# The first head pair of the global attention: token half 0 is brought into the preceding MLP, and its chunks among the row steps of half 1

**Profile.** The page is one execution under the profiler, slowest core; times in us unless marked ns, Lnnn a source line. Parts: engine busy times, 40 slices in busy tenths (PEclk is TensorE's granted clock), DMA queues, the critical chain, the costliest instruction groups (busy, mean ns, idle before and its releaser), DMA issues.

```text
span 3156.9 us, 58561 instructions
## 1 busy us (share of the span) xinstructions
PE 2795.0 (89%) x19008; PEld 1665.5 (53%) x19136; DVE 2046.9 (65%) x4307; ACT 2006.4 (64%) x5037; POOL 1219.4 (39%) x1228
## 2 busy tenths in 40 slices
PE   6996999899898799989989879998998987999898
PEld 4663444467566344446656534445665653444565
DVE  7765666477676566657767556665767755666675
ACT  5764666577676466657767646666766764665676
POOL 3331454433332244453343225554324313455432
PEclk8997999899899799999999979998998998999999
DMA  3000111000000011100000001110000001110000
GB/s 109 1 1 20 36 35 33 2 1 2 32 1 1 20 36 35 33 2 1 2 32 1 1 20 36 35 33 2 1 1 32 1 1 33 38 35 19 1 1 8
DMA packets 41277, 58.28 MB, mean 18 GB/s; under 512 B 9168, under 2 KB 30288, under 8 KB 40784
## 3 DMA queue, kind: packets, MB, share of 16 engines
q1 hardware_dynamic: 41040, 55.21, 5.6%
HBM read 53.09 MB, written 2.10 MB: 17 GB/s over the span
## 4 chain that ended last, share of the span: by engine, by line
PE 68%; ACT 12%; DVE 11%; issue 6%; POOL 1%; SPq 0%; DVEq 0%; DMA 0%; ACTq 0%; POOLq 0%
PE psum L632 7%; PE psum L611 6%; PE psum L583 5%; ACT psum L816 5%; PE psum L441 4%; PE psum L613 4%; PE psum L408 4%; PE psum L561 3%; PE psum L423 3%; DVE lsq L1211 3%; PE psum L381 3%; PE psum L492 3%; PE psum L355 3%; PE psum L356 2%; PE psum L357 2%
## 5 line engine op out<-in xcount | busy, mean ns | idle before, releaser
L919 ACT ACTIVATE aprobs<-psum,acol 128x512 f32<-128x512 f32 (+3 forms) x768 | 405.8, 577 | 377.1 <-PE psum L616 287.4
L1211 DVE CUSTOM_DVE_ANT_0 lsq<-psum,arow 128x512 f32<-128x512 f32 (+3 forms) x768 | 397.1, 554 | 273.9 <-PE psum L587 149.4
L310 POOL TENSOR_TENSOR acc<-acc,aprobs 128x512 f32<-128x512 f32 (+3 forms) x512 | 449.0, 900 | 282.7 <-ACT aprobs L919 282.3
L270 POOL TENSOR_TENSOR rot<-rot,tsin 128x512 f32<-128x512 f32 x256 | 327.8, 1282 | 565.3 <-DVE tsin L1027 565.3
L816 ACT ACTIVATE psum<-psum,negm 128x128 f32<-128x128 f32 x1024 | 355.7, 360 | 59.8 <-DVE negm L1038 59.8
L279 POOL TENSOR_TENSOR rot<-rot,rn 128x512 f32<-128x512 f32 x256 | 261.8, 1044 | 256.5 <-ACT rn L801 256.0
L632 PE MATMUL psum<-aprobs,v 128*64 128x512 f32 (+3 forms) x1536 | 330.8, 509 | 0.0
L611 PE MATMUL psum<-aqq,akk 128*128 128x512 f32 (+3 forms) x768 | 321.4, 419 | 4.0 <-ACT aqm L900 4.0
L441 PE MATMUL psum<-pt,vw 64*128 64x128 f32 x2048 | 281.1, 283 | 22.0 <-ACT pt L821 22.0
L441 PEld LDWEIGHTS psum<-pt,vw 64*128 64x128 f32 x2048 | 244.5, 187 | 65.5 <-issue 40.2
L613 PE MATMUL psum<-aqm,akl 96*128 96x512 f32 (+3 forms) x768 | 270.4, 352 | 0.0
(11 more groups left out here) (132 smaller groups left out, 6214.6 us busy)
## 6 DMA issues: line engine op xcount, KB each, us to landing
arow<-a_rows SPq DMA_DIRECT2D x64, 512.0 KB, 4.8
awq<-a_proj SPq DMA_DIRECT2D x64, 64.5 KB, 1.9
xn<-xt SPq DMA_DIRECT2D x5, 512.0 KB, 3.3
tab<-tables SPq DMA_DIRECT2D x2, 1024.0 KB, 9.4
awv<-a_val SPq DMA_DIRECT2D x32, 64.0 KB, 3.8
abv<-a_bv SPq DMA_DIRECT2D x32, 64.0 KB, 3.9
awo<-a_out SPq DMA_DIRECT2D x32, 64.0 KB, 1.8
out<-x SPq DMA_DIRECT2D x4, 512.0 KB, 2.7
```

The costliest lines, as they stand in the source:

```text
L270: nc.gpsimd.tensor_tensor(r, r, tsin[:, i, :], ALU.add).then_inc((addq_done, addk_done)[i], 1)
L310: nc.gpsimd.tensor_tensor(to, to, new, ALU.add).then_inc(acc_done[j], 1)
L919: fn(aprobs[:, c % 3, j, 0:qn], psum[:, 4 + j, 0:qn], ACT.Exp, bias=acol[:, q, j, kb:kb + 1], scale=D ** -0.5).then_inc(ap_done[j], 1)
L1211: last = nc.vector.tensor_tensor_reduce(junk[:, j, 0:kn], psum[:, 2 + j, 0:kn], arow[:, j, k:k + kn], 1.0, -3e38, ALU.add, ALU.max, accum_ ...
```

**Timings so far.**

- median of 3 runs: 3157.61 us (3157.2 to 3159.94)
- the profiled execution, its own time: 3158.68 us
- its span in the profile: 3156.9 us
- TensorE matmul busy: 2795.0 us, 89%
- VectorE busy: 2046.9 us, 65%
- ScalarE busy: 2006.4 us, 64%
- GpSimd busy: 1219.4 us, 39%
- mean granted TensorE clock: 0.954

**Reference program.**

```python
x = L0_attn_X
x = x + 0.5 * _L0_ffn_ref(_layernorm(x), ...)      # ph 0: layers 0 and 1
x = x + _L0_attn_ref(_layernorm(x), ...)           # global attention
x = x + 0.5 * _L0_ffn_ref(_layernorm(x), ...)      # ph 1
# _L0_attn_ref
qkv = X @ W_qkv + b_qkv
scores = einsum('bqhd,bkhd->bhqk', Q, K) / 8 + alibi      # causal
weights = softmax(scores)
return einsum('bhqk,bkhd->bqhd', weights, V).reshape(b, l, H * D) @ W_out + b_out
# the end of _layer: an MLP
h = layernorm(shift_token(x)) @ w1 + b1; a, g = split(h, 2)
x = x + (a * gelu(g)) @ w2 + b2
```

**Modification.** For the first pair of each sequence, the residual and the layer norm of half 0 are issued inside the last layer's MLP of half 1 (among `up(3)` to `up(5)`), its two projections before `up(5)`, and the values and row steps 0 and 1 before `down(1)`. Row steps 2 and 3 and the layer norm of half 1 follow. Chunks 0 to 3, which need half 0 alone, are issued among the projections of half 1 and row steps 4 to 11. The row steps of this pair alternate between banks 2, 3 and another two (4, 5 for steps 1 and 3; 0, 1 from step 5 on), and TensorE may run one row step ahead of VectorE (`depth` 1). The next pair's first projection comes after all row steps, the others at chunks 4 to 6, and its row steps at chunks 5 to 11. The order of the attention's buffers in SBUF, which share their space with those of the MLP, is changed.

```diff
+            acc = fs("acc", [P, 2, 2, HALF])
+            ot = fs("ot", [P, T])
+            aprobs = fs("aprobs", [P, 3, 2, HALF])
             aqq, akk = ...
...
+        FIRST_AT = {5: ROWS[0:1], 6: ROWS[1:3], 7: ROWS[3:5], 8: ROWS[5:7], 9: ROWS[7:9], 10: ROWS[9:10], 11: ROWS[10:11]}
+        ROW_BANK = (2, 4, 2, 4, 2, 0, 2, 0, 2, 0, 2, 0)
+        CEN_BANK, VAR_BANK = (1, 0), (2, 1)
...
# TensorE, in blocks
                 variance(1)
+                if entry is not None:
+                    entry[0]()
                 up(3)
                 up(4)
+                if entry is not None:
+                    entry[1]()
                 up(5)
+                if entry is not None:
+                    entry[2](lay)
                 if later is None:
                     down(1)
...
-                    pe.wait_ge(amax_done, g * NR + r)
+                    pe.wait_ge(amax_done, g * NR + r - depth)
...
+                def first_rows(steps):
+                    for r in steps:
+                        row_scores(s * APAIRS, 0, ROWS[r], ROW_BANK[r], 1 if r else 0)
+                def entry_norm():
+                    norm(0, None)
+                    norm_variance(0)
+                def entry_projections():
+                    pe.wait_ge(ln_done, (s * LNS + 1 + LAYERS) * 2 + 1)
+                    for j in range(2):
+                        project(s * APAIRS, 0, j, 0, j)
+                def entry_rows(lay):
+                    values(it, 0, 0, (alo_done, it * 4 + 1))
+                    first_rows((0,))
+                    pe.wait_ge(u_done, lay * (2 * HT) + 5)
+                    first_rows((1,))
+                def first_pair():
+                    first_rows((2,))
+                    norm(1, (avcopy_done, it * 2 + 1))
+                    first_rows((3,))
+                    pe.wait_ge(alo_done, it * 4 + 2)
+                    norm_variance(1)
+                    turn_maxima(it, 0, 7, (ymlp_done[1], (s * 2 + 1) * LAYERS))
+                    for j in range(2):
+                        scores(it, 0, 0, j, first=True)
+                    pe.wait_ge(ln_done, (s * LNS + 1 + LAYERS) * 2 + 2)
+                    for j in range(2):
+                        project(it, 0, j, 1, j)
+                    for j in range(2):
+                        scores(it, 0, 1, j)
+                    weighted(it, 0, 0)
+                    values(it, 1, 0, (alo_done, it * 4 + 3))
+                    first_rows((4,))
+                    for j in range(2):
+                        scores(it, 0, 2, j)
+                    weighted(it, 0, 1)
+                    pe.wait_ge(avcopy_done, it * 2 + 2)
+                    first_rows((5, 6))
+                    for j in range(2):
+                        scores(it, 0, 3, j)
+                    weighted(it, 0, 2)
+                    first_rows((7,))
+                    weighted(it, 0, 3)
+                    first_rows((8, 9, 10, 11))
+                    turn_maxima(it, 1, 7, (arow_done, it * 4 + 2))
+                    project(g, 1, 0, 0, 0, (amax_done, it * NR + NR))
+                    for j in range(2):
+                        scores(it, 0, 4, j)
+                    for c in range(4, NCH):
...
# ScalarE, in blocks
                 deviations(1)
+                    entry[0]()          # norm(0)
                 gelu(3)
                 gelu(4)
+                    entry[1]()          # keys of half 0, two heads
                 gelu(5)
...
# VectorE, in blocks
+                    entry[0](0)         # residual, half 0
                 scaled(1)
+                    entry[1](0)         # norm(0)
                 gated(3)
                 gated(4)
+                    entry[2]()          # parts of half 0, two heads
                 gated(5)
+                    entry[3]()          # values of half 0, row maxima 0 and 1
                 if later is None:
                     mlp_added(1)
```

More of the change, by code:

```diff
@@ L496, in layer, with blocks @@
                 return queries_keys, values, turned, scores, turned_probs, weighted, centred, variance, up, down
-            def blocks(this, lay, below, later):
+            def blocks(this, lay, below, later, entry):
                 (queries_keys, values, turned, scores, turned_probs, weighted, centred, variance, up, down) = this
@@ L550, in ffn @@
                 for l in range(LAYERS):
-                    blocks(parts[l], lay + l, parts[l - 1] if l else None, parts[l + 1] if l + 1 < LAYERS else None)
+                    blocks(parts[l], lay + l, parts[l - 1] if l else None, parts[l + 1] if l + 1 < LAYERS else None,
+                           entry if l + 1 == LAYERS else None)
             def attn(s):
@@ L652, in output, with pair @@
                     mm(psum[:, bank, :], awo[:, :], ot[:, half(b)], start=True, stop=True).then_inc(awo_done, 1)
-                def pair(it, q, first=False, last=False):
+                def pair(it, q, last=False):
                     def service(c):
@@ L659, in service @@
                             project(g, 1 - q, 0, 0, 1, (arow_done, it * 4 + 2))
-                        if c == 1 and not first:
+                        if c == 1:
                             summed(it - 1, 1, 0, (avcopy_done, it * 2 + 2))
@@ L664, in service @@
                             if not last:
-                                project(g, 1 - q, 1, 0, 0, (alo_done, g * 4 - 1) if first else (arc_done, it * 2))
-                        if c == 3 and not first:
+                                project(g, 1 - q, 1, 0, 0, (arc_done, it * 2))
+                        if c == 3:
                             output(it - 1, 0, 1, (arow_done, it * 4 + 4))
@@ L669, in service @@
                             project(g, 1 - q, 0, 1, 0, (alo_done, g * 4 + 2))
-                        if c == 5 and not first:
+                        if c == 5:
                             output(it - 1, 1, 1, (att_done, it * 2 - 1))
@@ L695, in pair @@
                             row_scores(it + 1, 1 - q, steps[-1])
-                        if c == 0 and not first:
+                        if c == 0:
                             row_scores(it, q, LATE)
-                it = s * APAIRS
-                pe.wait_ge(ln_done, (s * LNS + 1 + LAYERS) * 2 + 2)
-                for b in range(2):
-                    for j in range(2):
-                        project(it, 0, j, b, j, (alo_done, it * 4 + 1 + j) if b else None)
-                for b in range(2):
-                    values(it, b, 6 + b)
@@ L706, in attn @@
[L706 to L716, removed]
@@ L717, in attn, with norm @@
-                summed(it, 1, 0, (arc_done, it * 2))
-                output(it, 0, 2, (amax_done, it * NR + NR))
-                output(it, 1, 3, (amax_done, it * NR + NR))
+                def norm(b, free):
+                    ln = s * LNS + 1 + LAYERS
+                    pe.wait_ge(res_done, s * 4 + 1 + b)
+                    if b:
+                        pe.wait_ge(*free)
+                    mm(psum[:, CEN_BANK[b], :], centre[:, :], x[:, half(b)], start=True, stop=True).then_inc(cen_done, 1)
@@ new lines, in rest, with finish @@
+                def rest():
+                    first_pair()
+                    with pe.Fori(0, APAIRS // 2 - 1) as p:
+                        for i in range(2):
+                            pair(s * APAIRS + p * 2 + (1 + i), 1 - i)
+                    it = s * APAIRS + (APAIRS - 1)
+                    pair(it, 1, last=True)
+                    finish(it)
+                def finish(it):
+                    summed(it, 1, 0, (arc_done, it * 2))
+                    output(it, 0, 2, (amax_done, it * NR + NR))
+                    output(it, 1, 3, (amax_done, it * NR + NR))
@@ L721, in _ @@
+                return entry_norm, entry_projections, entry_rows, rest
             for l in range(LAYERS):
@@ L824, in layer, with blocks @@
                 return rounded_h, squares, norms, queries, values, weights, turned, centred_squares, deviations, gelu
-            def blocks(this, first, later):
+            def blocks(this, first, later, entry):
                 (rounded_h, squares, norms, queries, values, weights, turned, centred_squares, deviations, gelu) = this
@@ L884, in ffn @@
                 for l in range(LAYERS):
-                    blocks(parts[l], l == 0, parts[l + 1] if l + 1 < LAYERS else None)
+                    blocks(parts[l], l == 0, parts[l + 1] if l + 1 < LAYERS else None,
+                           entry if l + 1 == LAYERS else None)
             def attn(s):
@@ L920, in weights, with pair @@
                        scale=D ** -0.5).then_inc(ap_done[j], 1)
-                def pair(it, q, cols, first=False, last=False):
+                def pair(it, q, cols, last=False):
                     for c in range(NCH):
@@ L952, in attn, with norm @@
-                it = s * APAIRS + (APAIRS - 1)
-                pair(it, 1, None, last=True)
-                inverse_sums(it, 1, 0)
+                def norm(b):
```

(139 more changed lines are left out.)

77 lines of the change are left out of this document (53 added, 24 removed).

**Predicted.** A latency chain, not an engine, was taken to bound the kernel at the attention's entry. 26 us gained, less 2 to 3 given back and 1 to 2 for the clock, left about 22 per sequence, 88 in all: 3070 us, 3045 to 3108.

**After the run.** The edit saved 2.3% of the run time.

The changed kernel takes 3085.37 us (median of 4 runs, 3084.17 to 3090.83), the kernel before 3158.58 us beside it. The ratio is 0.9772, with a 95% interval of 0.9755 to 0.9789: 73.2 us less, or 18.3 us for each of the four sequences.

What follows compares the result with a forecast made beforehand.

Steps and rivals of the forecast that it cites:

- a chain of round trips: From 258 to 290 us, row steps go back and forth between TensorE and VectorE through one pair of banks; no engine bounds.
- The gain ahead of chunk 4: Chunk 4 of the first pair was to start at about 275 us, 26 us earlier, with chunks 0 to 3 hidden.
- The residual of half 1: Keys and parts ahead of the MLP's last gate were to end it some 3 to 5 us later, at about 248.
- From half 1's layer norm to row step 4: After the 5 us layer norm of half 1, chunk 0, projections and their parts were to take another 9 to 10 us.
- The row steps 4 to 11: 6.5 full-size steps, about 9 us; a second pair of banks removes most idle time: 10 to 11 us with what remains.
- from there to the exponentials of chunk 4: Between row steps 4 to 11 and chunk 4, turning the maxima was to add 1.5 us.
- The time given back: Chunks 4 to 11, with one more projection and row step and three sets of keys on ScalarE: 2 to 3 us.
- The clock: 1 to 2 us taken off, as the clock may stay low through part of the new entry.
- The other side: Delayed last gate and in-order waits stall MLP and queues, clock at 0.5; each entry grows 3 us: 3170 us; slower 0.05.

**Why the prediction held, and where it was off.**

**The cause.** The 73 us come from hiding a chain of small steps, four times, once at each sequence's entry into the attention ("an entry" below). Three runs undid one part each. With half 0's entry moved behind the MLP the kernel lost 53.6 us of the gain; with one pair of banks for the row steps, 33.8 us; with chunks 0 to 3 behind the row steps, 23.4 us. So the largest single part is that half 0's layer norm, projections, values and first row steps run while the MLP of half 1 goes on: they delay the residual of half 1 by 2.1 us in the first sequence, and with half 0's entry behind the MLP the same steps took 15.4 us of their own. The parts lean on one another (their sum, 110.8 us, is over 73.2), and none is to be had alone at its full price. The totals also hold time from elsewhere: with one pair of banks the stretch from half 1's residual to chunk 4 became 4.7 to 5.0 us longer for each entry, a little over half of the 8.4 us for an entry that the total shows.

**What bounded the kernel there.** The prediction said: a chain of round trips, not an engine, with the low clock a minor term. That held. The kernel before with its TensorE kept busy by spare matmuls had a granted clock of 1.00 in the row steps instead of 0.50, and gained 12.6 us, 17% of what the change gained. In its own stretch, from half 1's residual to chunk 4, it gained 2.7 us in the first sequence and 4.4 to 4.5 in the others. The Trainium skill, "TensorE: Matmul & The Clock Gate", What's actually happening, has it that activity lifts the engine from 1.2 to 2.4 GHz. The trace agrees: 0.50 in the row steps of the kernel before, 1.00 with the spare matmuls.

**The gain ahead of chunk 4.** Predicted 26 us for each sequence, less 1 to 2 for the clock; measured 25.1, 24.4, 22.4 and 24.0, 24.0 on average. The sum was right in part by luck, as terms that were off cancelled. The residual of half 1 came 2.1 to 2.5 us later in three sequences (4.0 in the third), not 3 to 5. From half 1's layer norm to row step 4 it was 7 us (252.0 to 259.1), not 9 to 10. The row steps 4 to 11 took 11.8 us with their first matmuls (259.15 to 270.95) where 10 to 11 was said. And from there to the exponentials of chunk 4 it took 5.0 us, not 1.5, with the next pair's first projection in between: on TensorE ahead of chunk 4's scores, at the low clock, and as keys on ScalarE ahead of the exponentials. The timeline of the changed kernel, TensorE's projection first, then ScalarE from the copied maxima to chunk 4:

```profile
271.94 1.91 PE L571 MATMUL psum<-h,awq 128*128 128x512 f32 x2
272.19 1.07 ACT L1003 ACTIVATE aqm<-psum 32x512 fp32r<-32x512 f32 x2 [8.77 <-PE psum L606]
273.89 1.38 ACT L995 ACTIVATE akk<-psum,awq 64x512 fp32r<-64x512 f32 x2 [0.64 <-PE psum L571]
275.30 0.63 ACT L998 ACTIVATE aqm<-aqq 64x512 fp32r<-64x512 f32 x1
275.95 1.27 ACT L1022 ACTIVATE aprobs<-psum,acol 128x512 f32<-128x512 f32 x2
```

The order of the work put them there: 1.9 us of projection on TensorE, 2.0 us of keys on ScalarE, partly at the same time. In the run with chunks 0 to 3 behind the row steps, where neither stood there, the first exponentials started 2.4 us after the last row maximum; counted in the same way it is 5.2 us in the changed kernel.

**The time given back, the term that was mis-sized.** The prediction allowed 2 to 3 us a sequence for chunks 4 to 11, which carry one more projection and row step of the next pair, with three sets of keys (projected keys, copied and rounded by ScalarE) in a row. It was 3.6 us in the sequence where the clock stayed at 1.00, and 5.1 to 6.3 in the three where it fell: 20.2 us in all, where 8 to 12 had been set aside. That is most of the 15 us between the 88 us forecast and the 73 measured; another 2 us are the 96 us ahead of chunk 4 instead of 98, and 1.7 us stand in the rest of the program. Two stretches of the changed kernel, each from chunk 4 to chunk 8 and on to the next pair's chunk 0, first sequence 1, then sequence 3 (busy us of TensorE, its weight loads, VectorE, ScalarE, GpSimd; then the granted clock):

```profile
275.95:289.97 14.02, 11.62 (x46) 5.00 (x47) 8.58 (x19) 11.06 (x17) 7.52 (x6) 1.00 0.05 12
289.97:305.62 15.65, 14.53 (x88) 7.68 (x87) 9.63 (x34) 6.10 (x12) 6.76 (x8) 1.00 0.02 5
1801.90:1817.31 15.41, 13.13 (x46) 5.18 (x47) 8.60 (x19) 11.05 (x17) 7.50 (x6) 0.89 0.04 11
1817.31:1834.30 16.99, 16.02 (x88) 8.00 (x87) 9.64 (x34) 6.13 (x13) 6.74 (x8) 0.90 0.02 5
```

The kernel before, from its chunk 4 to 8 and on to the next pair:

```profile
301.01:312.22 11.21, 10.97 (x48) 4.98 (x49) 6.88 (x20) 9.07 (x15) 7.54 (x6) 1.00 0.01 1
312.22:327.10 14.88, 13.76 (x84) 7.34 (x83) 9.03 (x31) 6.10 (x13) 6.74 (x8) 1.00 0.05 13
```

With the clock at 1.00 in both, TensorE is busy 26.15 us after and 24.73 us before: the added projection and row step are 1.4 us of the 3.6. The other 2.2 us is TensorE standing still, 3.5 us against 1.4. The longest two waits are these, in the timeline of TensorE in the changed kernel, one from the first sequence, then one from the second (both stand in both sequences, the first with 1.13 us in the second sequence):

```profile
276.69 0.51 PE L621 MATMUL psum<-aqq,akk 128*128 128x512 f32 x1 [1.37 <-ACT aprobs L1022]
...
1049.15 0.44 PE L593 MATMUL psum<-akk,aqq 64*128 64x384 f32 x2 [1.54 <-DVE mz L1379]
1049.61 0.69 PE L621 MATMUL psum<-aqq,akk 128*128 128x512 f32 x1
...
1050.62 0.77 PE L621 MATMUL psum<-aqq,akk 128*128 128x512 f32 x1
```

The first are the scores of chunk 5, waiting for a bank whose exponentials ScalarE did only after the keys shown above. The second is a row step held back by a row maximum, which waited on VectorE behind the parts of the fourth projection; TensorE takes its work in order, so the scores of chunk 8 stood behind it. ScalarE has three projections' keys among chunks 4 to 6 and is busy 11.06 us of 14.02. In the second sequence the clock falls right after the wait of 1.54 us: the score matmuls that follow take 0.69 and 0.77 us. In the first sequence the wait is just as long, the clock stays, and the same two take 0.47 us each. In a run with the row steps moved one chunk later the clock stayed up in three sequences of four and the stretch took 29.7 us, the same 3.6 us over the kernel before, with shorter waits in chunks 8 to 11 instead. So the 3.6 us didn't depend on which of these two places the row steps had, and the fall of the clock comes on top: 1.5, 1.6 and 2.7 us in the three sequences, 5.8 of the 20.2 us. Nor did the wait of 1.37 us set the time. In the run with chunks 0 to 3 behind the row steps ScalarE did these keys before chunk 4's scores were ready, TensorE did not wait there, and the stretch still took 29.7 us in both sequences with the clock at 1.00. What sets the 2.2 us of standing still stays open: no run took the third projection or the added row step out of these chunks.

**The clock.** The prediction took off 1 to 2 us a sequence for it, ahead of chunk 4. With spare matmuls there in the changed kernel that dip went away and chunk 0 to chunk 4 became 0.95 us shorter in each sequence, 3.8 us in all. A larger part, the 5.8 us above, lay behind chunk 4, where nothing had been set aside for the clock.

**The other side.** The prediction's worst case was that the MLP stalls behind the delayed last gate (the product `a * gelu(g)` of its last part). It did not: two sets of keys and parts stand ahead of the last gate, and half 1's residual was 2.1 to 4.0 us late.

**What to carry to other kernels.**

A latency chain split in halves pays most if the first half finds a stretch to hide in: with the same split but the first half issued behind the MLP, 73% of this gain was lost. A second pair of banks pays where producer and consumer take turns (8.4 us for an entry here by the total, 4.7 to 5.0 in its own stretch), even with other work among the turns. It also hid the producer's clock here: with the chunks taken out from among them, the eight steps 4 to 11 took 10.3 us at a granted clock of 0.50, and 10.9 us in the changed kernel. When work is pulled forward, look at the stretch behind it as well, at what is now crowded there and on which engine's queue: here 21% of what was won ahead of chunk 4 was given back in the eight chunks that follow.

**What the runs showed of the hardware that had not been expected.**

The same instructions cost more or less by where a fall of the clock lands, also far from an edit. In the changed kernel half 0's residual to half 1's is 17.8 us in sequences 1, 2 and 4 and 19.5 us in sequence 3. The stretch of sequence 3 in which it differs (busy us of TensorE, its weight loads, VectorE, ScalarE, GpSimd; then the granted clock):

```profile
1766.00:1774.00 8.00, 6.94 (x22) 2.88 (x22) 4.63 (x16) 0.91 (x1) 0.00 (x0) 0.79 0.00 0
```

Its granted clock is 0.79, and 1.00 in the same stretch of the first sequence. In the run with spare matmuls behind row steps 8 to 11 it was 19.4 to 19.5 us in all four sequences, though the edit stands behind that stretch. That took 4.9 us, more than the 3.8 us gained in the four entries; with some 8 us lost in other places that the edit doesn't touch, the kernel ended up no faster. One kernel differs from itself in the same way: the kernel before with spare matmuls took 3143.91 to 3145.54 us in four executions at mean granted clocks of 0.969 to 0.971, and 3168.87 us in the fifth at 0.961. The Trainium skill, "TensorE: Matmul & The Clock Gate", What's actually happening, has the number of slow matmuls at a kernel's start vary from run to run. No run here looked at that start, but these stretches vary likewise. An effect of 1 us for an entry can be read from such traces in its own stretch; the total time of these runs doesn't show it.
